# One batch's probabilities transposed in squares by VectorE and exchanged through DRAM, with new instruction orders

## The edit

- For the last batch (3) alone, TensorE no longer transposes the probabilities. VectorE transposes each tile in 32x32 squares (`square_blocks`) into the space of `w_raw`, four stores per half write them to DRAM, and one load per half brings them back, with the squares in their transposed places, into the space of `ctx_hi` (512 KB per half each way). ScalarE and VectorE then split each half, 128x1024, into `pt_hi` and `pt_lo`.
- The columns of batch 3's queries and probabilities are interleaved accordingly (`in_pairs`), and its first attention tile is computed in two halves of 256 columns (`attend_in_pairs`).
- `ln_w` is copied once into the bank `ps_turn[1]`, from which VectorE reads it in `centre`. The transposes of `turn_ffn` go through `ps_turn[0]` and, for some tiles, the score banks (`turn_bank`).
- All engines have new orders: `back` serves batches 0 and 1, `back_exchange` serves batch 2, `last` serves batch 3. The loads of the two gates come ahead of the contexts of batches 2 and 3.

The new orders of `back`, and some waits, are left out below.

```diff
...
+        blocks = w_raw[:, :, :].rearrange("p k n -> p (k n)")\
+                      .rearrange("p (h c k m) -> p h c k m", h=2, c=A, k=KN)
+        pt_raw = ctx_hi[:, 0:2, :, :].rearrange("p b k l -> p (b k l)").bitcast(f32)\
+                       .rearrange("p (h a k m) -> p h a k m", h=2, a=A, k=KN)
+        swap = nc.dram_tensor("prob_swap", (2, A, SQ, A, KN, PAIR), f32, kind="Internal").ap()
+
+        def pair_columns(tile, h):
+
+            return tile.rearrange("p (a m) -> p a m", a=A)[:, :, h * PAIR:(h + 1) * PAIR]
+
+        def turn_bank(b, t):
+            if b == B - 1:
+                return (ps_turn[0], ps_turn[0], ps_score[0], ps_score[1])[t]
+            if b == B - 2:
+                return ps_turn[0]
+            return (ps_turn[0], ps_score[1], ps_turn[0], ps_turn[0])[t]
+
...
             load_ctx(0)
             sp.dma_start(wq_sb[:, :, :], wq_t.rearrange("(p k) d -> p k d", p=P)).then_inc(wq_in, 16)
             load_ctx(1)
+            sp.dma_start(gates[:, 0:1], g_xattn.rearrange("(a n) -> a n", a=1).broadcast_to([P, 1]))\
+              .then_inc(gates_in, 16)
+            sp.dma_start(gates[:, 1:2], g_ffn.rearrange("(a n) -> a n", a=1).broadcast_to([P, 1]))\
+              .then_inc(gates_in, 16)
             for b in range(2, B):
                 load_ctx(b)
             for t in range(T):
                 load_x(0, t)
-            sp.dma_start(gates[:, 0:1], g_xattn.rearrange("(a n) -> a n", a=1).broadcast_to([P, 1]))\
-              .then_inc(gates_in, 16)
-            sp.dma_start(gates[:, 1:2], g_ffn.rearrange("(a n) -> a n", a=1).broadcast_to([P, 1]))\
-              .then_inc(gates_in, 16)
-            sp.dma_start(lnb_col[:, :], ln_bias_t[:, :]).then_inc(gates_in, 16)
             for t in range(T):
                 load_xt(0, t)
+            sp.dma_start(lnb_col[:, :], ln_bias_t[:, :]).then_inc(gates_in, 16)
             for k in range(KN):
                 sp.dma_start(w_raw[:, k, :], weight_t[k * P:(k + 1) * P, :]).then_inc(w_in[k], 16)
-            for row, dst in ((ln_weight, ln_w), (gamma, gain), (beta, shift)):
+            for row, dst, arrived in ((ln_weight, ln_w, ln_w_in), (gamma, gain, rows_in), (beta, shift, rows_in)):
...
+            def swap_write(h):
+
+                sp.wait_ge(blocks_done, HALF * (h + 1))
+                for a in range(A):
+                    sp.dma_start(swap[h, :, :, a, :, :].rearrange("c i k m -> i c k m"),
+                                 blocks[a * SQ:(a + 1) * SQ, h, :, :, :]).then_inc(swap_out[h], 16)
+
+            def swap_read(h):
+
+                sp.wait_ge(swap_out[h], 16 * A)
+                sp.dma_start(pt_raw[:, h, :, :, :].rearrange("p a k m -> p (a k m)"),
+                             swap[h].rearrange("c i a k m -> (c i) (a k m)")).then_inc(swap_back[h], 16)
...
+            store(0, 3)
+            load_next(1, 2)
+            load_next(1, 3)
+            load_next(2, 0)
+            store(1, 0)
+            store(1, 1)
+            store(1, 2)
+            store(1, 3)
+            swap_write(0)
+            load_next(2, 1)
+            swap_write(1)
+            swap_read(0)
+            swap_read(1)
+            load_next(2, 2)
...
+            def in_pairs(tile, outer):
+
+                return tile.rearrange(f"p ({outer} j) -> p t a j", t=T, a=A)
...
-                            mm = pe.matmul(proj_bank[B - 1][j][:, :], (w_hi, w_lo, w_hi)[n][:, k, :],
-                                           (ctx_hi, ctx_hi, ctx_lo)[n][:, i, k, :],
+                            bank = proj_bank[B - 1][j][:, :]
+                            rows = (ctx_hi, ctx_hi, ctx_lo)[n][:, i, k, :]
+                            mm = pe.matmul(in_pairs(bank, "t a") if j == 0 else bank, (w_hi, w_lo, w_hi)[n][:, k, :],
+                                           in_pairs(rows, "a t") if j == 0 else rows,
                                            start=(n == 0 and k == 0), stop=(n == 2 and k == KC - 1))
                         if n == 2:
                             mm.then_inc(proj_ready, 1)
...
@@ -427,7 +485,28 @@
             def turn_ffn(b, t):
                 pe.wait_ge(zw_done, T * b + t + 1)
-                turn(ps_turn[t % 2], zw[:, t, :], zt_ready)
+                if turn_bank(b, t) is ps_turn[0]:
+                    if T * b + t > 0:
+                        pe.wait_ge(zt_lo_done, T * b + (t if b >= B - 2 or t != 2 else 1))
+                else:
+                    pe.wait_ge(exp_done, min(T * (b + 1) + 2, T * B))
+                turn(turn_bank(b, t), zw[:, t, :], zt_ready)
+
+            def attend_in_pairs(b):
+
+                pe.wait_ge(xt_hi_done, T * b + 1)
+                pe.wait_ge(xt_lo_done, T * b + 1)
+                pe.wait_ge(x1_done, T * b - 1)
+                for h in range(2):
+                    pe.wait_ge(pt_hi_done, T * b + h + 1)
+                    for i, (lhs, rhs) in enumerate(((xt_hi, pt_hi), (xt_lo, pt_hi), (xt_hi, pt_lo))):
+                        if i == 2:
+                            pe.wait_ge(pt_lo_done, T * b + h + 1)
+                        for k in range(KN):
+                            mm = pe.matmul(pair_columns(ps_y[0][:, :], h), lhs[:, 0, k, :],
+                                           pair_columns(rhs[:, k, :], h),
+                                           start=(k == 0 and i == 0), stop=(k == KN - 1 and i == 2))
+                mm.then_inc(y_ready, 1)
...
+            def back_exchange(b):
+                scores(b + 1, 2)
+                attend(b, 1)
+                scores(b + 1, 3)
+                turn_ffn(b, 0)
+                attend(b, 2)
+                turn_ffn(b, 1)
+                attend(b, 3)
+                feed(b, 0)
+                turn_ffn(b, 2)
+                feed(b, 1)
+                turn_ffn(b, 3)
+                feed(b, 2)
+                feed(b, 3)
+                attend_in_pairs(b + 1)
...
             def last(b):
                 attend(b, 1)
+                turn_ffn(b, 0)
                 attend(b, 2)
-                turn_ffn(b, 0)
                 attend(b, 3)
+                t = T - 1
                 turn_ffn(b, 1)
                 feed(b, 0)
                 turn_ffn(b, 2)
                 feed(b, 1)
                 turn_ffn(b, 3)
                 feed(b, 2)
-                t = T - 1
                 pe.wait_ge(zt_lo_done, T * (b + 1))
                 pe.wait_ge(x1_done, T * b + 3)
                 for h, cols in enumerate(halves):
...
+                if T * b + t >= 2:
+                    act.wait_ge(ffn_ready, T * b + t)
                 nc.scalar.activation(zt_hi[:, t % 2, :, :],
-                                     ps_turn[t % 2][:, :].rearrange("p (k m) -> p k m", k=KN), ACT.Copy)\
+                                     turn_bank(b, t)[:, :].rearrange("p (k m) -> p k m", k=KN), ACT.Copy)\
...
+            def exchanged_prob_hi(b, h):
+                act.wait_ge(swap_back[h], 16)
+                act.wait_ge(y_ready, T * b)
+                nc.scalar.activation(pt_hi[:, :, :].rearrange("p k (a m) -> p k a m", a=A)[:, :, :, h * PAIR:(h + 1) * PAIR],
+                                     pt_raw[:, h, :, :, :].rearrange("p a k m -> p k a m"), ACT.Copy)\
+                         .then_inc(pt_hi_done, 1)
+
+            def back_exchange(b):
+                normalise(b + 1, 0)
+                exps(b + 1, 1)
+                exps(b + 1, 2)
+                normalise(b + 1, 1)
+                normalise(b + 1, 2)
+                square_x1(b, 0)
+                exps(b + 1, 3)
+                turned_ffn_hi(b, 0)
+                square_x1(b, 1)
+                normalise(b + 1, 3)
+                turned_ffn_hi(b, 1)
+                stats_x(b + 1, 0)
+                split_xt(b + 1, 0)
+                stats_x(b + 1, 1)
+                square_x1(b, 2)
+                turned_ffn_hi(b, 2)
                 turned_ffn_hi(b, 3)
-                bias_x(b + 1, (0, 1))
+                exchanged_prob_hi(b + 1, 0)
+                split_xt(b + 1, 1)
+                square_x1(b, 3)
+                exchanged_prob_hi(b + 1, 1)
+                bias_x(b + 1, (0,))
+                bias_x(b + 1, (1,))
+                bias_x(b + 1, (2,))
+                split_xt(b + 1, 2)
                 split_xt(b + 1, 3)
-                bias_x(b + 1, (2, 3))
+                bias_x(b + 1, (3,))
...
+            act.wait_ge(proj_lo, 8)
+            nc.scalar.activation(ps_turn[1][:, :], ln_w[:, :], ACT.Copy).then_inc(ln_w_moved, 1)
             act.wait_ge(xt_hi_done, HALF)
...
@@ -762,8 +904,22 @@
             def centre(b, t):
                 dve.wait_ge(mean2_done, T * b + t + 1)
                 nc.vector.scalar_tensor_tensor(out=zw[:, t, :], in0=x1_buf[b % 2][:, t, :], scalar=neg_mean2[:, t:t + 1],
-                                               in1=ln_w[:, :], op0=ALU.add, op1=ALU.mult)\
+                                               in1=ps_turn[1][:, :], op0=ALU.add, op1=ALU.mult)\
                          .then_inc(zw_done, 1)
+
```

(231 more changed lines are left out.)

18 lines of the change are left out of this document (2 added, 16 removed).

## What the kernel has to compute

```python
def attend(teacher_logits, teacher_features):
    query = jnp.einsum('bnc,dc->bnd', teacher_features, Wq) + bq
    key = jnp.einsum('bnc,dc->bnd', teacher_features, Wk) + bk
    energy = jnp.einsum('bnd,bmd->bnm', query, key)
    attention = jax.nn.softmax(energy, axis=-1)
    return jnp.einsum('bln,bmn->blm', teacher_logits, attention)

def ffn(x):
    mean = jnp.mean(x, axis=-1, keepdims=True)
    var = jnp.mean(jnp.square(x - mean), axis=-1, keepdims=True)
    xn = (x - mean) * jax.lax.rsqrt(var + EPS) * ln_weight + ln_bias
    out = jnp.einsum('bsk,ok->bso', xn, jnp.sign(weight))
    return out * jnp.max(jnp.abs(weight)) * gamma + beta

x = x + jnp.tanh(g_xattn[0]) * attend(_layernorm(x), ctx_1024)
x = x + jnp.tanh(g_ffn[0]) * ffn(_layernorm(x))
```

## Baseline

| what | value |
|---|---|
| median of 3 timed runs | 123.71 us (123.65 to 123.78) |
| profiled execution, first to last instruction (span) | 121.7 us |
| granted TensorE clock, mean | 1.000 |
| TensorE busy | 117.5 us, 97% |
| VectorE busy | 94.9 us, 78% |
| ScalarE busy | 85.8 us, 71% |
| GpSimd busy | 96.5 us, 79% |
| chain that ended last | TensorE 96%, VectorE 2% |
| `pt_lo` on VectorE, 128x512 from PSUM | 0.68 us each |
| `zw` on VectorE, 128x512, `ln_w` from SBUF | 1.05 and 1.41 us each (two buffers) |
| `pt_hi` on ScalarE, 128x512 from PSUM | 0.60 us each |
| row maximum, exponential, scaling, 128x512 | 0.68, 0.68, 0.72 us each |
| 256 KB transfer, issue to landing | 2.0 us (store), 2.9 us (load of `xt_raw`) |

### One profiled run, no edit

The page is one execution under the profiler, slowest core; times in us unless marked ns, Lnnn a source line. Parts: engine busy times, 40 slices in busy tenths (PEclk is TensorE's granted clock), DMA queues, the critical chain, the costliest instruction groups (busy, mean ns, idle before and its releaser), DMA issues.

```text
span 121.7 us, 1899 instructions
## 1 busy us (share of the span) xinstructions
PE 117.5 (97%) x568; PEld 95.4 (78%) x568; DVE 94.9 (78%) x190; ACT 85.8 (71%) x183; POOL 96.5 (79%) x111
## 2 busy tenths in 40 slices
PE   7999999999999999999999999999999999999980
PEld 6478888888887988878889888878888888888870
DVE  0178989987996995699957992998859948988991
ACT  3454899999999979267998794469997972245200
POOL 2249999929079989999985999994748999999970
PEclk9999999999999999999999999999999999999999
DMA  3999699743562320027761302557000013220045
GB/s 104 338 337 342 195 404 370 257 143 107 137 187 108 96 76 5 3 104 270 270 218 32 140 5 86 169 176 240 18 0 5 5 57 115 86 86 0 0 153 192
DMA packets 10109, 17.15 MB, mean 141 GB/s; under 512 B 1522, under 2 KB 2036, under 8 KB 10100
## 3 DMA queue, kind: packets, MB, share of 16 engines
q1 hardware_dynamic: 9808, 16.78, 40.4%
q10 hardware_dynamic: 292, 0.26, 0.7%
HBM read 12.59 MB, written 4.19 MB: 138 GB/s over the span
## 4 chain that ended last, share of the span: by engine, by line
PE 96%; DVE 2%; issue 0%
PE ps_y L446 37%; PE ps_ffn L459 23%; PE ps_score L381 7%; PE ps_turn L413 6%; PE ps_score L413 3%; PE ps_score L536 3%; PE ps_y L413 3%; PE ps_ffn L348 2%; PE ps_turn L333 2%; PE ps_y L404 2%; PE ps_ffn L404 2%; PE ps_score L390 1%; PE ps_turn L381 1%; PE ps_y L528 1%; PE ps_ffn L475 1%; PE ps_ffn L357 1%
## 5 line engine op out<-in xcount | busy, mean ns | idle before, releaser
L951 POOL TENSOR_TENSOR xt_lo<-xt_raw,xt_hi 128x512 fp32r<-128x512 f32 x16 | 22.0, 1380 | 5.6 <-ACT xt_hi L587 3.2
L446 PE MATMUL ps_y<-pt_hi,xt_hi 128*128 128x512 f32 x64 | 18.0, 402 | 0.0
L446 PE MATMUL ps_y<-pt_hi,xt_lo 128*128 128x512 f32 x64 | 17.5, 395 | 0.0
L446 PE MATMUL ps_y<-pt_lo,xt_hi 128*128 128x512 f32 x64 | 17.5, 395 | 0.0
L459 PE MATMUL ps_ffn<-w_sign,zt_hi 128*128 128x512 f32 x60 | 17.2, 408 | 0.0
L459 PE MATMUL ps_ffn<-w_sign,zt_lo 128*128 128x512 f32 x60 | 16.5, 396 | 0.0
L575 ACT ACTIVATE prob<-ps_score,neg_max 128x512 f32<-128x512 f32 x14 | 9.5, 681 | 9.9 <-DVE neg_max L723 9.9
L446 PEld LDWEIGHTS ps_y<-pt_hi,xt_lo 128*128 128x128 f32 x64 | 12.0, 188 | 2.9
L446 PEld LDWEIGHTS ps_y<-pt_lo,xt_hi 128*128 128x128 f32 x64 | 12.0, 188 | 2.9
L790 DVE SCALAR_TENSOR_TENSOR ffn<-ps_ffn,rstd,gain 128x512 f32<-128x512 f32 x14 | 10.4, 745 | 4.6 <-PE ps_ffn L459 3.1
L446 PEld LDWEIGHTS ps_y<-pt_hi,xt_hi 128*128 128x128 f32 x64 | 11.7, 188 | 2.4
(11 more groups left out here) (192 smaller groups left out, 273.3 us busy)
## 6 DMA issues: line engine op xcount, KB each, us to landing
xt_raw<-in_x_t_dram SPq DMA_DIRECT2D x16, 256.0 KB, 2.9
ctx_sb<-in_ctx_t_dram SPq DMA_DIRECT2D x8, 256.0 KB, 5.1
x_sb<-in_x_dram SPq DMA_DIRECT2D x8, 256.0 KB, 4.6
ctx_sb<-in_x_dram SPq DMA_DIRECT2D x8, 256.0 KB, 5.7
out_dram<-x SPq DMA_DIRECT2D x8, 256.0 KB, 2.0
out_dram<-ctx_sb SPq DMA_DIRECT2D x7, 256.0 KB, 2.0
w_raw<-in_weight_t_dram SPq DMA_DIRECT2D x4, 256.0 KB, 6.9
ln_w<-in_ln_weight_dram SPq DMA_DIRECT2D x1, 256.0 KB, 5.8
```

The lines of the kernel that those rows point to most:

```text
L446: mm = pe.matmul(ps_y[t % 2][:, :], lhs[:, t, k, :], rhs[:, k, :], start=(k == 0 and i == 0), stop=(k == KN - 1 and i == 2))
L951: nc.gpsimd.tensor_tensor(xt_lo[:, t, :, :], xt_raw[:, t, :, :], xt_hi[:, t, :, :].bitcast(f32), ALU.subtract).then_inc(xt_lo_done, 1)
```

## Timing with the edit

The edit cost 1.2% of the run time.

The changed kernel took 124.69 us (median of four runs, 124.57 to 125.17) against 123.68 us (122.64 to 123.78) for the kernel before in runs beside it: a ratio of 1.0121, 95% interval 1.0081 to 1.0161. Medians here are over all runs, while ratios leave disturbed executions out, so the two can differ by some tenths of a per cent.

What follows compares the result with a forecast made beforehand. TensorE was taken to bound the kernel from beginning to end; 1.66 us off it for the sixteen transposes, with 0.2 us allowed for small waits and the tail unchanged, gave 122.2 us, range 121.6 to 123.2 us, chance of faster 0.87.

Steps and rivals of the forecast that it cites:

- the sixteen transposes: Batch 3 on TensorE: taking them off saves 1.23 and 0.35 us, plus 0.08 us in matmuls behind a transpose, together 1.66 us.
- 0.2 us for small waits: Allowance for the stage with the exchange, where VectorE's last remainder was expected to come close.
- The strongest way to a slower kernel: In-order queues bring the exchanged half some 2.3 us later than TensorE needs it; 124.3 us; slower had chance 0.07.
- TensorE bounds the kernel: Whole kernel: TensorE is 96% of the chain that ended last; only work off it or waits before it move the end.
- The time from TensorE's last matmul to the end: End of the kernel: the tail behind TensorE was forecast as unchanged.
- the attention tile computed in two halves: Batch 3's first attention tile: halving adds nothing, 24 matmuls of 256 columns taking 2.83 us against 2.82 for twelve whole.
- the exchange fits: Between batch 3's last scores and first attention tile: 10 to 12 us of exchange work within about 14.8 us on TensorE.

## Review

### Why the prediction was wrong

The main cause of the loss is a 2 KB load. The three small loads (two gates and the layer norm's bias column `lnb_col`) count on one semaphore, and ScalarE's tanh of the gates waits for all three. The change moved `lnb_col` behind four 256 KB loads, so that it landed at 18.5 us instead of 15.6; ScalarE waited 2.2 us, and TensorE 1.43 us for what stood behind tanh in ScalarE's order. With that load on a semaphore of its own, the changed kernel took 123.16 us against 123.16 for the kernel before, a ratio of 0.9976 instead of 1.0121. With the three loads moved alone, in the kernel before, the ratio was 1.0139.

- The step that failed is the sum itself. The forecast took from the time before only the sixteen transposes, 1.66 us, and added 0.2 us for small waits in the exchange; the start of the program stood in it at nothing, although the diff moved `lnb_col` there while the awaited count of 48, 16 for each of the three loads, stayed. The start took TensorE 6.29 us instead of 4.55, 1.74 more, and 4.59 once the load had a semaphore of its own. The strongest way to a slower kernel was looked for in the exchange as well, and it was not there.
- The 0.2 us for small waits was too small as well. TensorE's waits before it transposed batch 2's last centred tile and in batch 3's second attention tile were 0.37 and 0.56 us, 0.93 together. VectorE, which centred that tile late, released the first; before the second, one of GpSimd's instructions on two columns took 1.05 us instead of 0.19 while VectorE computed the remainder (`pt_lo`) of the exchanged probabilities. Largely for this reason the changed kernel without the wait for `lnb_col` gained only 0.2%, where 1.2% was forecast. With instructions moved earlier on three engines too, it took 122.48 us, a ratio of 0.9931; with GpSimd's order changed once more 122.47, a ratio of 0.9934.
- That TensorE bounds the kernel, so that only work taken off it or a wait put before it moves the end, was right: nearly all that was measured, both ways, was of these two kinds. The time from TensorE's last matmul to the end stayed as it was (3.77 us after, 3.74 before).
- That the sixteen transposes are worth 1.66 us was right in size. Once instructions on three engines had been moved earlier, TensorE went from batch 2's first attention tile to batch 3's second in 27.35 us instead of 29.00, 1.65 us less, although the attention tile computed in two halves took 0.05 us more than forecast.
- That the exchange fits came out, but not by the forecast's sum. Its whole path, from the last scores to the last remainder, was put at 10 to 12 us, against 14.8 until the first attention tile; it took 17.3 us. TensorE had no gap there because the tile is computed in two halves, and the second half's remainder is read 2.4 us after the tile's start; it was ready 0.2 us before that. That part of the outcome was luck.

With the terms as they were measured, TensorE's budget closes: +1.74 at the start, -1.22 for the stage with the exchange, its wait included, +0.65 for the rest of batch 3 with the second wait, +0.24 in batches 0 and 1, together +1.41 us, and the kernel took 1.2% more, about 1.5 us. Of the 0.24 us, the 0.09 of batch 1 stand in all four kernels with the new orders (25.05 or 25.06 us instead of 24.96) and not in the kernel before with its loads moved (24.96); which step costs them is open.

### What to carry to other kernels

When a diff moves a small load, look up who waits on its semaphore and for which count: a count shared by several loads is reached when the last of them lands, and an engine that works through its instructions in order hands that wait to all that stands behind. Sum the whole program, the start too, and not only the stage that the change is about. When work is taken off the bounding engine, its successors are needed earlier by as much, so every engine that feeds it there needs that much slack.

### What the runs showed of the hardware

- A load of 2 KB took as long as the 256 KB loads around it: 7.0 us from issue to landing, with the median of the four `xt_raw` tiles ahead of it in the first 24 us at 6.9. In the kernel before, ahead of those tiles, it took 7.1 us. Its small size did not bring it in sooner, and issued later it landed later (18.5 us instead of 15.6).
- VectorE and GpSimd held each other up when VectorE read two operands from SBUF. With `ln_w` in SBUF the centring took 0.73 to 1.90 us, on average 1.05 and 1.41 in its two buffers; with `ln_w` in PSUM all sixteen took 0.72 to 0.75. The exchanged remainder, both of whose operands lie in SBUF, brought the effect back: beside it GpSimd's instruction on two columns took 1.05 us instead of 0.19, and one of the two remainders took 2.02 us instead of 1.23 beside GpSimd's work. The Trainium skill, page "SBUF — State Buffer", section "Who interferes with whom", says that a VectorE instruction with two SBUF inputs contends with a GpSimd instruction that reads SBUF, while one with at most one, outside the two-port performance modes, does not. The traces agree, with 1.05 against 0.19 us beside two inputs and 0.72 to 0.75 us for every centring with one.
- The 32x32 transpose on VectorE cost about as much as any other pass over the tile:

```profile
L914 DVE STREAM_TRANSPOSE w_raw<-prob 128x512 f32<-128x512 f32 x4 | 2.8, 702 | 0.2 <-ACT prob L679 0.2
```

That row of the profile after (busy us, mean ns, idle before) gives 0.70 us for a tile of 128x512, about what the remainder of a probability tile took from PSUM before (0.68 us).
